# Cross-attention: TensorE's work of a batch grouped by kind of matmul, maxima subtracted on VectorE, the mask added behind the scores

### What does this kernel compute?

```python
x = x + self_attention(layernorm(x))
x = x + cross_attention(ctx, layernorm(x), ctx)        # the stage that changes
x = x + experts(layernorm(x))                          # top 2 of 8 experts

# cross_attention, for 64 batches of 64 tokens, D = 128, 16 heads of 64:
q = einsum('bsd,hde->bhse', queries, Wq)
k = einsum('bsd,hde->bhse', keys, Wk)
v = einsum('bsd,hde->bhse', values, Wv)
scores = einsum('bhqe,bhke->bhqk', q, k) / sqrt(HD)
scores = where(tril, scores, -1e30)
attn = softmax(scores, axis=-1)
out = einsum('bhqk,bhke->bhqe', attn, v)
return concat_of_heads(out) @ Wo
```

### Which lines change?

The mask matmuls (L954) move behind the scores, and the mask's operand is stored four times over, so that it is read as 512 plain columns. The matmul that adds the negated maxima (L1003) is gone; VectorE adds them itself, from PSUM into a new SBUF buffer `low`, and ScalarE takes the exponential of `low`. The scores' banks are free once VectorE has read them. TensorE's order in a slot becomes: transposes of the probabilities, product with v, scores and mask (even slots), q projection, k projection, out product (odd slots), v projection; the product with v comes one slot later than before. VectorE takes the maximum of an odd slot ahead of the normalisation, and the layer norm of the routing (`r_xn`) earlier.

```diff
         self.wo = f32("ca_wo", 8, P)
-        self.later_keys = f32r("ca_later_keys", P)
...
             act.wait_ge(s_mturned, 1)
-            nc.scalar.copy(later.later_keys[:, :], ps_z[:, 0:P]).then_inc(s_conv, 1)
...
     v_all = f32("v", 2, TPS, H2 * HD2)
-    neg_max = f32r("neg_max", 2, HALF)
...
                 if live(n, 4 * STEPS):
-                    wait(act, S["shifted"], n + 1)
+                    wait(act, S["lowered"], n + 1)
                     wait(act, S["normalised"], n - 1)
-                    nc.scalar.activation(raised[:, u % 2, :, :].rearrange("p a k -> p (a k)"), ps_st[u % 2][:, :],
-                                         ACT.Exp).then_inc(S["exp"], 1)
+                    nc.scalar.activation(raised[:, u % 2, :, :].rearrange("p a k -> p (a k)"),
+                                         low[:, u % 2, :, :].rearrange("p a k -> p (a k)"), ACT.Exp).then_inc(S["exp"], 1)
...
+                def normalise():
+                    if live(n - 1, 4 * STEPS):
+                        old = (u - 1) % 2
+                        wait(dve, S["exp"], n)
+                        nc.vector.tensor_reduce(sums[:, :], raised[:, old, :, :], axis=AX.X, op=ALU.add).then_inc(S["summed"], 1)
+                        wait(dve, S["summed"], n)
...
+                        tt(probs[:, old, :, :], raised[:, old, :, :], recip[:, :].unsqueeze(2).broadcast_to([P, HALF, SEQ]), ALU.mult)\
+                          .then_inc(S["normalised"], 1)
+
...
+                def maximum():
+                    if live(n, 4 * STEPS):
+                        scores = ps_st[u % 2][:, :].rearrange("p (a k) -> p a k", a=HALF)
+                        wait(dve, S["scores"], 2 * s + u // 2 + 1)
+                        wait(dve, S["exp"], n - 1)
+                        nc.vector.tensor_reduce(neg_max[:, u % 2, :], scores, axis=AX.X, op=ALU.max, negate=True)\
+                          .then_inc(S["max"], 1)
+                        wait(dve, S["max"], n + 1)
+                        tt(low[:, u % 2, :, :], scores, neg_max[:, u % 2, :].unsqueeze(2).broadcast_to([P, HALF, SEQ]), ALU.add)\
+                          .then_inc(S["lowered"], 1)
+
+                if u % 2:
+                    maximum()
+                normalise()
...
-                if live(n, 4 * STEPS):
-                    scores = ps_st[u % 2][:, :].rearrange("p (a k) -> p a k", a=HALF)
-                    wait(dve, S["scores"], 2 * s + u // 2 + 1)
-                    wait(dve, S["shifted"], n - 1)
-                    nc.vector.tensor_reduce(neg_max[:, u % 2, :], scores, axis=AX.X, op=ALU.max, negate=True)\
-                      .then_inc(S["max"], 1)
+                if u % 2 == 0:
+                    maximum()
...
+                if u == 1 and live(s - 2, STEPS):
+                    wait(dve, R["rstd"], s - 1)
+                    wait(dve, R["xn_copied"], s - 3)
+                    for t in range(TPS):
+                        ins = nc.vector.tensor_scalar(r_xn[:, par, t, :], tile_of_x(TPS * (s - 2) + t),
+                                                      r_mean_var[:, t, 0:1], r_rstd[:, t:t + 1], ALU.subtract, ALU.mult)
+                    ins.then_inc(R["xn"], 1)
...
@@ -947,13 +959,46 @@
                 n = 4 * s + u
                 t, r = u // 2, u % 2
                 if r == 0 and live(n, 4 * STEPS):
-
-                    wait(pe, S["filled"], 12 * (s + 1))
-                    wait(pe, S["exp"], n)
-                    for h0 in range(2):
-                        nc.tensor.matmul(ps_st[h0][:, :].rearrange("p (a k) -> p a k", a=4), ident_r[:, :],
-                                         later_keys[:, :].unsqueeze(1).broadcast_to([P, 4, P]), start=True, stop=False,
-                                         skip_group_check=True)
+                    wait(pe, S["filled"], 12 * (s + 1) - 1)
+                    if not live(n - 2, 4 * STEPS):
+                        wait(pe, S["lowered"], n)
+                if live(n - 3, 4 * STEPS):
+                    wait(pe, S["p_copied"], n - 2)
+                    if r == 1:
+                        wait(pe, S["o_copied"], n - 3)
+                if live(n - 2, 4 * STEPS):
+                    wait(pe, S["normalised"], n - 1)
+                    wait(pe, S["p_copied"], n - 2)
+                    for a in range(4):
+                        if a == 3 and r == 0 and live(n, 4 * STEPS):
+                            wait(pe, S["lowered"], n)
+                        ins = nc.tensor.transpose(ps_pt[:, a * P:(a + 1) * P],
+                                                  probs[:, r, 2 * a:2 * a + 2, :].rearrange("p b k -> p (b k)"), ident[:, :])
+                    ins.then_inc(S["p_transposed"], 1)
+                if u == 1 and live(s - 3, STEPS):
+
+                    wait(pe, R["mask"], s - 2)
+                    wait(pe, S["xT_lo"], cap(s + 3, STEPS))
+                    wait(pe, S["residual"], cap(TPS * (s - 1), TILES))
+                    by_expert = taken[:, :, :].rearrange("p t e -> p (t e)")
+                    nc.tensor.matmul(ps_m[:, 0:TPS * E], tri[:, :], by_expert, start=True, stop=True)
+                    nc.tensor.matmul(ps_m[:, TPS * E:2 * TPS * E], ones[:, :], by_expert, start=True, stop=True)\
+                      .then_inc(R["counted"], 1)
+                if live(n - 3, 4 * STEPS):
+
+                    owner, tile, old = ((1 - par, 0), (1 - par, 1), (1 - par, 1), (par, 0))[u] + (1 - r,)
+                    for a in range(4):
+                        for h1 in range(2):
+                            h = 4 * a + 2 * h1 + old
+                            for b in range(2):
+                                keys_of = slice(64 * b, 64 * b + 64)
+                                ins = nc.tensor.matmul(ps_o[b][64 * h1:64 * h1 + 64, (2 * a + old) * SEQ:(2 * a + old + 1) * SEQ],
+                                                       v_all[keys_of, owner, tile, HD2 * h:HD2 * h + HD2],
+                                                       pT[keys_of, old, a, 64 * h1:64 * h1 + 64], start=True, stop=True,
+                                                       tile_position=(64 * b, 64 * h1), skip_group_check=True)
+                    ins.then_inc(S["pv_product"], 1)
+                if r == 0 and live(n, 4 * STEPS):
+
                     for a in range(4):
                         for b in range(2):
                             tok = slice(P * t + SEQ * b, P * t + SEQ * b + SEQ)
@@ -962,25 +1007,14 @@
                                     half_of = slice(64 * h0, 64 * h0 + 64)
                                     ins = nc.tensor.matmul(ps_st[h0][64 * h1:64 * h1 + 64, (2 * a + b) * SEQ:(2 * a + b + 1) * SEQ],
                                                            q_all[half_of, par, 2 * a + h1, tok], k_all[half_of, par, 2 * a + h1, tok],
-                                                           start=False, stop=True, tile_position=(64 * h0, 64 * h1),
+                                                           start=(a == 0 and b == 0), stop=(a == 3 and b == 1), tile_position=(64 * h0, 64 * h1),
                                                            skip_group_check=True)
+                if r == 0 and live(n, 4 * STEPS):
+
+                    for h0 in range(2):
+                        ins = nc.tensor.matmul(ps_st[h0][:, :], ident_r[:, :], later_keys[:, :, :].rearrange("p a k -> p (a k)"),
+                                               start=False, stop=True, skip_group_check=True)
                     ins.then_inc(S["scores"], 1)
-                if live(n - 2, 4 * STEPS):
-                    wait(pe, S["normalised"], n - 1)
-                    wait(pe, S["p_copied"], n - 2)
-                    for a in range(4):
-                        ins = nc.tensor.transpose(ps_pt[:, a * P:(a + 1) * P],
-                                                  probs[:, r, 2 * a:2 * a + 2, :].rearrange("p b k -> p (b k)"), ident[:, :])
-                    ins.then_inc(S["p_transposed"], 1)
-                if u == 1 and live(s - 3, STEPS):
-
-                    wait(pe, R["mask"], s - 2)
-                    wait(pe, S["xT_lo"], cap(s + 3, STEPS))
-                    wait(pe, S["residual"], cap(TPS * (s - 1), TILES))
-                    by_expert = taken[:, :, :].rearrange("p t e -> p (t e)")
-                    nc.tensor.matmul(ps_m[:, 0:TPS * E], tri[:, :], by_expert, start=True, stop=True)
-                    nc.tensor.matmul(ps_m[:, TPS * E:2 * TPS * E], ones[:, :], by_expert, start=True, stop=True)\
-                      .then_inc(R["counted"], 1)
                 if live(s + 1, STEPS):
                     q_or_k_fill(s, par, u, 0)
                 if u == 0 and live(s + 2, STEPS):
@@ -989,6 +1023,8 @@
                     for tile in range(TPS):
                         ins = nc.tensor.transpose(ps_m[:, tile * P:(tile + 1) * P], xn[:, par, tile, :], ident[:, :])
                     ins.then_inc(S["transposed"], 1)
+                if live(s + 1, STEPS):
```

(72 more changed lines are left out.)

### What does the profiler show before the change?

One profiled execution on the slowest core, in us unless ns is written; L12 is line 12 of the kernel. 1 busy time (PEld: TensorE's weight loads), 2 busy tenths in 40 slices (PEclk: granted clock), 3 DMA queues, 4 the chain that ended last, 5 costly groups with the idle time before them and its releaser, 6 DMA issues. The chain is left out here.

```text
span 853.3 us, 25195 instructions
## 1 busy us (share of the span) xinstructions
PE 699.4 (82%) x8931; PEld 602.6 (71%) x8931; DVE 523.5 (61%) x1578; ACT 452.1 (53%) x990; POOL 260.1 (30%) x354
## 2 busy tenths in 40 slices
PE   2888888888488999999999999999883099999940
PEld 2766666665366878887878888888662099999940
DVE  5687778776534456666665566565555167777715
ACT  2465556554345565556565556655531166777720
POOL 3112221220021113322233333321133136777750
PEclk9799999999789999999999999999985589999975
DMA  8000100001160000000000000000001423222209
GB/s 274 16 20 19 25 25 18 18 25 26 38 236 8 8 9 20 15 22 13 12 19 19 19 19 19 12 10 4 15 20 35 78 58 82 65 74 73 59 11 295
DMA packets 45433, 39.10 MB, mean 46 GB/s; under 512 B 14769, under 2 KB 41010, under 8 KB 45121
## 3 DMA queue, kind: packets, MB, share of 16 engines
q1 hardware_dynamic: 34704, 26.86, 11.1%
q0 software_dynamic: 4544, 8.47, 3.2%
q10 hardware_dynamic: 6128, 3.02, 1.3%
HBM read 24.48 MB, written 14.76 MB: 46 GB/s over the span
## 5 line engine op out<-in xcount | busy, mean ns | idle before, releaser
L1123 POOL DMA_INDIRECT results_by_token<-ex_y,ex_dest x78 | 79.1, 1014 | 25.6 <-issue 23.4
L779 DVE TENSOR_REDUCE ca_sums<-ca_raised 128x8 f32<-128x512 f32 x64 | 43.7, 683 | 54.8 <-ACT ca_raised L741 52.9
L1234 PE MATMUL ex_o<-ex_w_now,ex_hT 128*128 128x128 f32 x624 | 75.7, 275 | 0.0
L1234 PEld LDWEIGHTS ex_o<-ex_w_now,ex_hT 128*128 128x128 f32 x624 | 72.8, 192 | 0.0
L676 POOL DMA_INDIRECT rows_by_expert<-ro_rows,ro_place_u x64 | 63.8, 996 | 22.9 <-issue 22.6
L1019 PE MATMUL ca_m<-ca_wo,ca_oT 128*128 128x128 f32 x512 | 68.5, 291 | 2.5 <-DVE ro_place L831 2.1
L716 ACT COPY ca_pT<-ca_pt 128x512 f32<-128x512 f32 x64 | 37.6, 588 | 61.2 <-PE ca_pt L972 61.2
L796 DVE TENSOR_REDUCE ca_neg_max<-ca_st 128x8 fp32r<-128x512 f32 x64 | 44.0, 688 | 38.9 <-PE ca_st L963 34.0
L1019 PEld LDWEIGHTS ca_m<-ca_wo,ca_oT 128*128 128x128 f32 x512 | 64.6, 204 | 3.4 <-issue 3.1
L365 DVE TENSOR_REDUCE sa_z<-sa_ps_s 128x8 f32<-128x512 f32 x64 | 43.3, 676 | 38.7 <-PE sa_ps_s L463 37.7
L1147 ACT ACTIVATE ex_hT<-ex_h,ex_b_now 128x256 f32<-128x256 f32 x156 | 61.9, 474 | 4.9 <-PE ex_h L1223 4.5
(11 more groups left out here) (199 smaller groups left out, 2069.8 us busy)
## 6 DMA issues: line engine op xcount, KB each, us to landing
ex_rows<-rows_by_expert SPq DMA_DIRECT2D x39, 130.0 KB, 2.2
w<-in_ff_w SPq DMA_DIRECT2D x2, 2048.0 KB, 9.9
co_both<-results_by_token SPq DMA_DIRECT2D x8, 512.0 KB, 7.7
ca_keys<-in_ctxT SPq DMA_DIRECT2D x16, 128.0 KB, 2.1
out_x<-x_sb ACTq DMA_DIRECT2D x8, 256.0 KB, 6.7
results_by_token<-ex_y,ex_dest POOLq DMA_INDIRECT x78
sa_scratch_even<-sa_att SPq DMA_DIRECT2D x32, 32.0 KB, 1.6
sa_attT<-sa_scratch_even SPq DMA_DIRECT2D x8, 128.0 KB, 2.1
```

The costliest lines, as they stand in the source:

```text
L779: nc.vector.tensor_reduce(sums[:, :], raised[:, old, :, :], axis=AX.X, op=ALU.add).then_inc(S["summed"], 1)
L1123: nc.gpsimd.indirect_dma_start(result_dram, at, y[:, q, h, :], None, bounds_check=TOPK * BATCH * SEQ - 1, oob_is_err=False)\
L1234: ins = nc.tensor.matmul(ps_o[q][:, h * P:(h + 1) * P], hT[:, q, c, h * P:(h + 1) * P], w2_now[:, (slot - 1) % SLOTS, c, :], start=(c == 0 ...
```

### How long did it take before?

| | before |
|---|---|
| median of 3 runs | 853.84 us (849.68 to 854.65) |
| profiled execution | 855.16 us |
| its span | 853.3 us |
| TensorE busy (PE) | 699.4 us, 82% of the span |
| VectorE busy (DVE) | 523.5 us, 61% |
| ScalarE busy (ACT) | 452.1 us, 53% |
| GpSimd busy (POOL) | 260.1 us, 30% |

### Faster or slower?

The edit hardly moved the run time (+0.46%).

The changed kernel takes 854.83 us (median of 12 runs, 853.22 to 859.2); the kernel before, run beside it, 851.02 us (12 runs, 848.94 to 855.31). The ratio is 1.0046, with a 95% interval of 1.0028 to 1.0064: slower by half a per cent, where 824 us was forecast.

A forecast was written before the change was run, and what follows sets the result against it. The prediction took TensorE to bound the cross-attention. Removing 2.2 us a step, less 0.3 us for waits, gives 1.9 x 16, about 30 us: 854 - 30 = 824 us, range 809 to 843 us.

The forecast's parts named there:

- TensorE sets the pace where nothing else holds it: Cross-attention step: TensorE is the limit, matmuls covering 23.27 of 24.19 us, so what leaves its queue shortens all 16 steps.
- 2.2 us leave each step: TensorE's queue: removing the matmul that adds the maxima saves 2 x 0.30 + 2 x 0.80 = 2.2 us a step.
- putting the small-tile matmuls next to each other, counted as nothing: TensorE's order: products with v next to the scores save a few changes of tile shape, for which nothing is counted.
- VectorE has room for four more passes: VectorE: four added passes of about 0.69 us, 2.8 us a step, make 18.1 of the 22.0 us left; it fits.
- I take off 0.3 us a step for such waits: Slots 0 and 1: VectorE's routing part ends close to where TensorE wants probabilities, routing mask and banks; 0.3 us a step.
- 24.19 - 1.9: Cross-attention step: 1.9 us off each of 16 steps, about 30 us in all.
- The other side that the prediction feared: Every slot: ScalarE's late v copies make TensorE wait 0.7 us; step 24.8 us, kernel about 864 us; slower by over 1%: 0.06.

### Why was the prediction wrong?

The forecast was 824 us, 809 to 843; measured were 854.83 us against 851.02 us for the kernel before.

**The main cause.** In slot 1 TensorE writes the routing counts into a PSUM bank which its out product, a little later in the same slot, writes again. VectorE must have read them first (`ro_place`), and it works in program order. In the kernel before, that reading ended at 448.79 us and the out product started at 448.88: just in time, with no wait in the profile. Its timelines of VectorE and TensorE, one line each:

```profile
448.62 0.17 DVE L831 TENSOR_TENSOR ro_place<-ro_filled,ca_m 128x16 f32<-128x16 f32 x1
```

```profile
448.88 2.02 PE L1019 MATMUL ca_m<-ca_wo,ca_oT 128*128 128x128 f32 x16
```

The change put two subtractions of 0.7 us and a layer norm of 0.5 us ahead of it in VectorE's queue and moved the scores, on which that queue hangs, 1.0 us back in TensorE's order (VectorE's first maximum starts 2.95 us behind the start of slot 0, 459.98 less 457.03, instead of 1.97 us, 442.09 less 440.12). Counted from the out product before it, the reading now ends after 13.6 us (454.54 to 468.13) instead of 12.1 (436.72 to 448.79), and TensorE is ready for the bank after 11.7 us (466.21) instead of 12.2 (448.88). It starts at 468.19. So TensorE waited 2.0 us for `ro_place` in every step with routing. With those three small additions of VectorE moved ahead of the maximum and nothing else changed, the wait was gone, the step fell from 24.45 to 22.15 us and the kernel to 811.82 us, 4.7% under the kernel before and inside the range that was forecast. The same move in the kernel before made it 0.5% slower, so the gain is the wait, not the move.

**That TensorE sets the pace where nothing else holds it, and that 2.2 us leave each step: right, and rather low.** Its busy time per step fell from 23.27 to 21.43 us, and in the first steps, which carry no routing yet, two pairs of slots take 21.33 us in the changed kernel (10.68 and 10.65) against 24.07 before (291.58 to 315.65), 2.7 us less. The second of these pairs in the changed kernel, by the out products at its two ends:

```profile
293.48 1.95 PE L1047 MATMUL ca_m<-ca_wo,ca_oT 128*128 128x128 f32 x16
304.13 1.05 PE L1047 MATMUL ca_m<-ca_wo,ca_oT 128*128 128x128 f32 x8
```

That is 0.3 us a pair better than removing the matmuls alone would give (2.7 less 2.2, over two pairs); putting the small-tile matmuls next to each other, counted as nothing, may be the reason, but no run isolates it.

**That VectorE has room for four more passes: right, and not enough.** The pass costs 0.69 us, as forecast, and with the counts read early VectorE is busy 18.64 of 22.15 us while the kernel is 4.7% faster than before. Room was judged by the sum over a step. What counted was when one result in its queue came.

**The step that failed: "I take off 0.3 us a step for such waits".** The prediction did name the danger, the routing part of VectorE in slots 0 and 1, and named probabilities, routing mask and banks as what TensorE would want. But it gave this a lump sum where the two timelines held the number: 0.09 us between the end of `ro_place` and the out product in the kernel before, and two passes of 0.69 us and a layer norm of 0.5 us put ahead of it, an estimate of 1.8 us of wait in hindsight. Measured were 3.0 us of waits in a step with routing, 2.0 us for `ro_place` and 1.0 us for the q copy, which ScalarE takes behind an exponential that waits for VectorE; the step took 24.45 us where 22.3 (24.19 - 1.9) was forecast. Only the first of the two waits cost time. With that exponential moved out of the way alone the kernel took 854.44 us, no change; with the counts read early as well it took 810.11 us, against 811.82 without moving it, which is within the noise. The time then goes into a wait of the count matmuls for another reading of VectorE out of the same bank.

**The other side that the prediction feared was not the one.** It feared that ScalarE, held up ahead of its v copies, would make TensorE wait 0.7 us in every slot, 864 us in all. No wait of TensorE for a v copy shows between 305 and 560 us; the time ended on the other side by another queue.

**Which part of the change loses the time.** The subtraction moved to VectorE alone, with TensorE's old order, took 853.83 us, a loss of 0.4% with waits of 1.4 us for `ro_place`, 0.6 us for the gate logits and 0.5 us for the q copy in a step. The changed kernel with only the layer norm of the routing moved back took 840.82 us, with the wait for `ro_place` down from 2.0 to 1.5 us: the 0.5 us taken out ahead of that one read came off the wait in full. That this gained 14 us and not the 6.6 us of 0.5 us in each of the 13 steps with routing lies for 4.8 us in drops of TensorE's granted clock that no longer happened and for 4.2 us in the shorter drain (the two profiled executions lie 15.7 us apart).

**The ledger.** By the out products of TensorE the changed kernel is 11.5 us ahead at step 2 (304.13 against 315.65), before the routing starts. Through the next 11 steps it loses 7.9 us, at 24.92 us each (578.24 - 304.13, over 11) against 24.21 (581.91 - 315.65, over 11); three of them are the longer for a drop of TensorE's clock. Through the drain, the last steps, where the longest waits for `ro_place` are 3.9 and 2.2 us against 0.6 and 1.5, it loses another 5.3 us. VectorE's `rt_ends`, which closes the stage, comes at 659.80 us against 658.21.

The Trainium skill (PSUM — Partial Sum Buffer, section "PSUM bank collisions raise a hardware error") says that two engines must be kept apart by bank and 32-partition quadrant, not by address. By that, moving the counts to free columns of the same bank would not take the wait away, since TensorE would still write the bank while VectorE reads it; no run here shows it. The same page (section "Engine vs sequencer instructions") calls VectorE's queue strictly first in, first out. The trace agrees: the counts lay ready at 463.96 us and were read from 467.59 us, behind everything that the program puts ahead of them.

### What carries over to other kernels?

Before work is added to an engine that seems to have room, list for each of its queue's results the slack to whoever waits for it, not only the sum: a wait that the profile does not show may have been met by 0.09 us. Where somebody waits for a small read that frees a shared PSUM bank, the read belongs as far ahead in the reader's queue as its data allow, ahead of long passes whose results are wanted later; where nobody waits for it, the same move is no gain (it cost the kernel before 3.6 us). When a large saving moves the time by nothing, the waits view of the new trace names the result that came late, and moving that one instruction tests it.

### What did the runs show of the hardware?

TensorE's clock fell in a stage with only short waits. In the changed kernel the waits of 1.03 us (at 435.3 us) and 2.03 us (at 440.1 us) stood in one pair of slots. Ahead of the drop TensorE had matmuls for 1.37 of 3.40 us, and 1.3 us behind the end of the second wait the granted clock fell from its upper level (1.00, 2.4 GHz) to the lower (0.50, 1.2 GHz), by the windows view:

```profile
439.80:443.20 3.40, 1.37 (x12) 1.16 (x11) 2.95 (x18) 1.30 (x3) 0.00 (x0) 1.00 0.00 0
443.40:446.80 3.40, 3.40 (x14) 2.71 (x13) 1.80 (x5) 0.59 (x1) 2.30 (x4) 0.50 0.06 21
```

A pair of out products with such a drop in it takes 12.43 us instead of 10.80 (442.11 to 454.54, against 468.19 to 478.99). This happened three times between 305 and 560 us, 4.8 us in all, in some steps and not in others with the same waits. With the longer wait at 1.5 us (the layer norm moved back), or gone (the counts read early), and the 1.0 us wait still there, it did not happen in that stretch. With the longer wait at 2.1 us and the 1.0 us wait broken up into 0.2 and 0.6 us (the exponential of the gates moved) it again happened three times. So a wait can cost more than its length, and an experiment that shortens it can gain more than it takes away.
